# A metaformer block on one core: three small VectorE casts dropped, the table's zeros written in three pieces, and half of the query products moved ahead of the output projection

### What is the reference?

```python
x = x + conv(_ln_c(x))                       # attention, below
t = x.reshape(32, 256, 192)
t = t + ffn(_ln_t(t))                        # experts, below

# attention
xn = layernorm(x) * ln_gamma + ln_beta
q, k, v = split(xn @ w_qkv, 3)               # 12 heads of 16
q, k = relu(q) + 1e-6, relu(k) + 1e-6
kv = einsum('bhnwd,bhnwe->bhnde', k, v)      # one 16x16 per piece and head
kv = einsum('ij,bhjde->bhide', w_piece, kv)
out = einsum('bhnwd,bhnde->bhnwe', q, kv)
return out @ w_out + b_out

# experts
shared = (silu(xf @ Wg_s) * (xf @ Wu_s)) @ Wd_s
logits = xf @ W_router + expert_bias
top_vals, top_idx = top_k(logits, 2)
rw = softmax(top_vals)
routed = sum over the two experts e of rw * ((silu(xf @ Wg_r[e]) * (xf @ Wu_r[e])) @ Wd_r[e])
return shared + routed
```

### Which lines change?

- The two expert numbers of each token are no longer copied to f32 (`top_f`): the comparison `one_hot` reads them as integers.
- VectorE sums the places straight into `places`; `place_f` and both copies of `store_places` are gone. GpSimd makes the integer `place` itself, just ahead of its scatters.
- The zeros are written by three DMAs of the SyncE queue, one in each of the steps 0 to 2, from `xn2` (128 partitions, 24 runs of 432 elements in place of 96 partitions with 6 runs of 2304). The first `normalise2` waits for them, in place of the first `own_heads`.
- TensorE does `apply_q` of the first half before `project_out` and `transpose_x2`.

```diff
-ZERO_RUN = 6
+ZERO_RUN, ZERO_PARTS = 24, 3
...
-        zero_run = TABLE * ENTRY // (HALF * ZERO_RUN)
-        zero_u = kvbd[:, :, :, :].rearrange("p h i c -> p (h i c)")[:, 0:zero_run].bitcast(U32)
+        zero_run = TABLE * ENTRY // (P * ZERO_RUN)
+        zero_u = xn2[:, :, :].rearrange("p j c -> p (j c)")[:, 0:zero_run].bitcast(U32)
...
@@ sync, step_a
                 if parts(s, 1):
                     load_expert_part(s, 1)
+                if s.number() is not None and 0 <= s.number() < ZERO_PARTS:
+                    if s.number() == 0:
+                        sp.wait_ge(zero_made, 1)
+                    runs = slice(s.number() * ZERO_RUN // ZERO_PARTS, (s.number() + 1) * ZERO_RUN // ZERO_PARTS)
+                    sp.dma_start(table.rearrange("(p n q) o -> p n (q o)", p=P, n=ZERO_RUN)[:, runs, :],
+                                 zero_u.unsqueeze(1).to_broadcast([P, ZERO_RUN // ZERO_PARTS, zero_run])).then_inc(table_zero, 16)
...
@@ gpsimd, scatter
+                reach_alone(pool, pool_passed, (places_ok, s.n(k + 1)))
+                pool.tensor_copy(place[:, slot, :], places[:, bass.ds(s.linear(U, s.u + k), 1), :].rearrange("p o c -> p (o c)")).then_inc(place_ok, 1)
                 reach_alone(pool, pool_passed, (ids_ok, s.n(k + 1)), (place_ok, s.n(k + 1)))
...
@@ vector
-            def number_experts(s, k):
-                reach(dve, top_i_ok, s.n(k + 1))
-                reach(dve, hot_ok, s.n(k))
-                dve.tensor_copy(top_f[:, :, :], top_i[:, :, 0:2]).then_inc(top_f_ok, 1)
...
-                dve.tensor_tensor(hot[:, s.slot(k, 2), :, :, :].rearrange("p j k e -> p (j k) e"),
-                                  iota_e[:, :].unsqueeze(1).to_broadcast([P, 2 * J, E]),
-                                  top_f[:, :, :].rearrange("p j k -> p (j k)").unsqueeze(2).to_broadcast([P, 2 * J, E]),
+                dve.tensor_tensor(hot[:, s.slot(k, 2), :, :, :],
+                                  iota_e[:, :].unsqueeze(1).unsqueeze(1).to_broadcast([P, J, 2, E]),
+                                  top_i[:, :, 0:2].unsqueeze(3).to_broadcast([P, J, 2, E]),
                                   ALU.is_equal).then_inc(hot_ok, 1)
...
-                dve.tensor_reduce(place_f[:, :], hot_rank[:, :, :, :].rearrange("p j k e -> p (j k) e"), AX.X,
-                                  ALU.add).then_inc(place_f_ok, 1)
...
-                dve.tensor_copy(place[:, slot, :], place_f[:, :]).then_inc(place_ok, 1)
-                dve.tensor_copy(places[:, bass.ds(s.linear(U, s.u + k), 1), :].rearrange("p o c -> p (o c)"),
-                                place_f[:, :]).then_inc(places_ok, 1)
...
+                dve.tensor_reduce(places[:, bass.ds(s.linear(U, s.u + k), 1), :].rearrange("p o c -> p (o c)"), ranks,
+                                  AX.X, ALU.add).then_inc(places_ok, 1)
...
@@ scalar
-            act.wait_ge(zero_made, 1)
-            act.dma_start(table.rearrange("(p n q) o -> p n (q o)", p=HALF, n=ZERO_RUN),
-                          zero_u.unsqueeze(1).to_broadcast([HALF, ZERO_RUN, zero_run])).then_inc(table_zero, 16)
...
@@ tensor, step_a
-                                 (-1, mix_kv), (1, transpose_x), (-2, project_out), (-3, transpose_x2),
-                                 (-1, lambda s, k: apply_q(s, k, 0)), (-1, lambda s, k: apply_q(s, k, 1))):
+                                 (-1, mix_kv), (1, transpose_x), (-1, lambda s, k: apply_q(s, k, 0)),
+                                 (-2, project_out), (-3, transpose_x2), (-1, lambda s, k: apply_q(s, k, 1))):
```

More of the change, by code:

```diff
@@ L182, in metaformer @@
         top_i = sb("top_i", [P, J, 8], U32)
-        top_f = sb("top_f", [P, J, 2])
         hot = sb("hot", [P, 2, J, 2, E])
@@ L191, in metaformer @@
         hot_rank = sb("hot_rank", [P, J, 2, E])
-        place_f = sb("place_f", [P, J * 2])
         place = sb("place", [P, 2, J * 2], U32)
@@ L288, in metaformer @@
             sem, ("x2_ps_ok", "x2t_ok", "logit_ps_ok", "logit_ok", "top_ok", "top_i_ok", "gap_ok"))
[L289 to L292, removed]
+        hot_ok, taken_ok, taken_b_ok, sum_ok, so_far_ok = map(
+            sem, ("hot_ok", "taken_ok", "taken_b_ok", "sum_ok", "so_far_ok"))
+        rank_ps_ok, rank_ok, hot_rank_ok, place_ok, places_ok = map(
+            sem, ("rank_ps_ok", "rank_ok", "hot_rank_ok", "place_ok", "places_ok"))
         ids_ok = sem("ids_ok")
@@ L534, in scatter @@
                 if s.number() == -k:
-                    pool.wait_ge(table_zero, 16)
+                    pool.wait_ge(table_zero, 16 * ZERO_PARTS)
                 reach_alone(pool, pool_passed, (scattered[slot], s.linear(16 * 4 * 2, 16 * 4 * ((s.u + k) // 2))))
                 pool.tensor_scalar(ids[:, slot, :, :], ids[:, slot, :, :], 2 * TOK, 0, ALU.add, ALU.add).then_inc(ids_ok, 1)
+                reach_alone(pool, pool_passed, (places_ok, s.n(k + 1)))
+                pool.tensor_copy(place[:, slot, :], places[:, bass.ds(s.linear(U, s.u + k), 1), :].rearrange("p o c -> p (o c)")).then_inc(place_ok, 1)
                 reach_alone(pool, pool_passed, (ids_ok, s.n(k + 1)), (place_ok, s.n(k + 1)))
@@ L699, in own_heads @@
             def own_heads(s, k, h):
-                if s.number() == -k:
-                    dve.wait_ge(table_zero, 16)
                 reach(dve, mix_ok[h], s.n(k + 1))
@@ L745, in normalise2 @@
             def normalise2(s, k):
+                if s.number() == -k:
+                    dve.wait_ge(table_zero, 16 * ZERO_PARTS)
                 reach(dve, rstd2_ok, s.n(k + 1))
@@ L767, in experts @@
             def experts(s, k):
-                reach_alone(dve, dve_passed, (top_ok, s.n(k + 1)), (top_f_ok, s.n(k)))
+                reach_alone(dve, dve_passed, (top_ok, s.n(k + 1)), (hot_ok, s.n(k)))
                 for j in range(J):
@@ L777, in store_gap, with one_hot @@
                 dve.tensor_tensor(gap, top[:, :, 1], top[:, :, 0], ALU.subtract).then_inc(gap_ok, 1)
-            def number_experts(s, k):
+            def one_hot(s, k):
                 reach(dve, top_i_ok, s.n(k + 1))
-                reach(dve, hot_ok, s.n(k))
-                dve.tensor_copy(top_f[:, :, :], top_i[:, :, 0:2]).then_inc(top_f_ok, 1)
-            def one_hot(s, k):
-                reach(dve, top_f_ok, s.n(k + 1))
                 reach(dve, places_ok, s.n(k - 2 + 1))
                 reach(dve, taken_ok, s.n(k - 2 + 1))
-                dve.tensor_tensor(hot[:, s.slot(k, 2), :, :, :].rearrange("p j k e -> p (j k) e"),
-                                  iota_e[:, :].unsqueeze(1).to_broadcast([P, 2 * J, E]),
-                                  top_f[:, :, :].rearrange("p j k -> p (j k)").unsqueeze(2).to_broadcast([P, 2 * J, E]),
+                dve.tensor_tensor(hot[:, s.slot(k, 2), :, :, :],
+                                  iota_e[:, :].unsqueeze(1).unsqueeze(1).to_broadcast([P, J, 2, E]),
+                                  top_i[:, :, 0:2].unsqueeze(3).to_broadcast([P, J, 2, E]),
                                   ALU.is_equal).then_inc(hot_ok, 1)
@@ L803, in own_ranks @@
                 reach(dve, rank_ok, s.n(k + 1))
-                reach(dve, place_f_ok, s.n(k))
+                reach(dve, places_ok, s.n(k))
                 for j in range(J):
@@ L810, in sum_places @@
             def sum_places(s, k):
+                ranks = hot_rank[:, :, :, :].rearrange("p j k e -> p (j k) e")
                 reach(dve, hot_rank_ok, s.n(k + 1))
-                reach(dve, places_ok, s.n(k))
-                dve.tensor_reduce(place_f[:, :], hot_rank[:, :, :, :].rearrange("p j k e -> p (j k) e"), AX.X,
-                                  ALU.add).then_inc(place_f_ok, 1)
[L816 to L820, removed]
-                dve.tensor_copy(place[:, slot, :], place_f[:, :]).then_inc(place_ok, 1)
-                dve.tensor_copy(places[:, bass.ds(s.linear(U, s.u + k), 1), :].rearrange("p o c -> p (o c)"),
-                                place_f[:, :]).then_inc(places_ok, 1)
[L825 to L833, removed]
+                dve.tensor_reduce(places[:, bass.ds(s.linear(U, s.u + k), 1), :].rearrange("p o c -> p (o c)"), ranks,
+                                  AX.X, ALU.add).then_inc(places_ok, 1)
             def step_a(s):
@@ L837, in step_a @@
                     dve.wait_ge(small_in, 16 * 10)
-                for k, stage in ((-3, moments2), (-3, invert2), (-3, normalise2), (-5, store_gap), (-6, store_places_next),
+                for k, stage in ((-3, moments2), (-3, invert2), (-3, normalise2), (-5, store_gap),
                                  (1, statistics), (-2, split_o),
@@ L843, in step_a @@
                                  (-5, sum_places), (0, k_map), (-1, lambda s, k: own_heads(s, k, 1)),
-                                 (-4, number_experts), (-5, store_places_at_once), (1, split_x_low), (-4, one_hot),
+                                 (1, split_x_low), (-4, one_hot),
                                  (-2, residual), (-2, statistics2)):
```

### What does the profiler show before the change?

One profiled execution on the slowest core, in us unless ns is written; L12 is line 12 of the kernel. 1 busy time (PEld: TensorE's weight loads), 2 busy tenths in 40 slices (PEclk: granted clock), 3 DMA queues, 4 the chain that ended last, 5 costly groups with the idle time before them and its releaser, 6 DMA issues.

```text
span 1211.8 us, 31762 instructions
## 1 busy us (share of the span) xinstructions
PE 1060.7 (88%) x8745; PEld 929.6 (77%) x8746; DVE 884.1 (73%) x2367; ACT 572.7 (47%) x1346; POOL 611.5 (50%) x957
## 2 busy tenths in 40 slices
PE   0799888888888888559999999999999999999996
PEld 0576656566656665449989999899999999999995
DVE  2488999989898988856555555555555568989886
ACT  1687666667676665213333333333333334333332
POOL 2356777777777777642222222222222206666665
PEclk9899999999999999669999999999999999999998
DMA  7022121212121221212222222222222225555554
GB/s 226 27 69 81 60 72 59 69 62 74 58 68 58 81 70 48 80 45 68 66 68 68 68 64 68 68 65 68 67 65 68 68 77 154 163 163 164 162 158 121
DMA packets 108755, 103.31 MB, mean 85 GB/s; under 512 B 34849, under 2 KB 97378, under 8 KB 108130
## 3 DMA queue, kind: packets, MB, share of 16 engines
q1 hardware_dynamic: 91346, 65.91, 18.2%
q0 software_dynamic: 16768, 31.48, 9.4%
q10 hardware_dynamic: 592, 5.31, 1.3%
HBM read 61.94 MB, written 40.70 MB: 85 GB/s over the span
## 4 chain that ended last, share of the span: by engine, by line
PE 42%; issue 8%; POOL 6%; POOLq 1%; DMA 0%; DVE 0%; ACT 0%; DVEq 0%
PE bank L1084 24%; PE bank L1253 11%; POOL vx L602 5%; PE bank L1264 4%; PE bank L1231 3%; POOL tile_places L599 1%; DMA vx<-xn_rows,tile_ids 0%; POOL table L543 0%; DMA vx<-y_rows,tile_places 0%; POOLq L599 0%; POOLq L91 0%; POOLq L105 0%; POOLq L112 0%; POOLq L80 0%; DVE vx L945 0%
## 5 line engine op out<-in xcount | busy, mean ns | idle before, releaser
L586 POOL DMA_INDIRECT vx<-xn_rows,tile_ids x133 | 125.7, 945 | 325.1 <-DMA tile_ids<-table 195.0
L1062 ACT ACTIVATE oh<-bank 128x384 fp32r<-128x384 f32 x200 | 98.3, 491 | 322.8 <-PE bank L1264 322.8
L987 ACT ACTIVATE vx<-vs,piece 128x384 f32<-128x384 f32 x320 | 174.6, 604 | 71.8 <-PE bank L1127 71.7
L940 DVE TENSOR_TENSOR vx<-vx,bank 128x384 f32<-128x384 f32 x200 | 110.7, 553 | 126.3 <-ACT vx L1071 112.2
L1253 PE MATMUL bank<-wd,oh 128*128 (+1 forms) x600 | 176.7, 349 | 5.5 <-DVE ol L920 5.5
L1084 PE MATMUL bank<-wa_h,xh 128*128 (+1 forms) x400 | 153.6, 384 | 22.3 <-issue 22.3
L543 POOL DMA_INDIRECT table<-ids,place x128 | 128.4, 1003 | 87.3 <-DVE place L821 55.7
L602 POOL DMA_INDIRECT vx<-y_rows,tile_places x128 | 123.3, 964 | 67.5 <-POOL tile_places L599 46.0
L1071 ACT ACTIVATE vx<-bank 128x384 f32<-128x384 f32 x200 | 98.4, 492 | 97.1 <-PE bank L1084 91.5
L920 DVE TENSOR_TENSOR ol<-bank,oh 128x384 fp32r<-128x384 f32 x200 | 111.4, 557 | 40.3 <-ACT oh L1062 38.6
L952 DVE TENSOR_REDUCE vx<-bank 128x192 f32<-128x384 f32 x200 | 111.3, 557 | 39.6 <-PE bank L1253 39.6
(11 more groups left out here) (186 smaller groups left out, 2378.3 us busy)
## 6 DMA issues: line engine op xcount, KB each, us to landing
y_rows<-vx SPq DMA_DIRECT2D x136, 96.0 KB
xn_rows<-xn SPq DMA_DIRECT2D x32, 256.0 KB, 2.0
vx<-xn_rows SPq DMA_DIRECT2D x64, 128.0 KB
xin<-in_x_dram SPq DMA_DIRECT2D x32, 192.0 KB, 2.5
res_rows<-res SPq DMA_DIRECT2D x32, 192.0 KB
xin<-res_rows SPq DMA_DIRECT2D x64, 96.0 KB
out_dram<-vx SPq DMA_DIRECT2D x64, 96.0 KB
table<-kvbd ACTq DMA_DIRECT2D x1, 5184.0 KB, 23.0
```

The lines of the kernel that those rows point to most:

```text
L586: pool.indirect_dma_start(xg[:, slot, :], None, xn2_rows, bass.IndirectOffsetOnAxis(ap=tile_ids[:, slot:slot + 1], axis=0)).then_inc(xg_in ...
L987: ins = act.activation(vx[:, :, i, :], vs[:, :, :], ACT.Copy, scale=piece[:, i:i + 1])
```

### What were the times without the change?

| | |
|---|---|
| median of 3 runs | 1214.9 us (1213.65 to 1215.3) |
| profiled execution, time | 1213.67 us |
| profiled execution, span | 1211.8 us |
| PE, DVE, ACT, POOL busy, share of the span | 88%, 73%, 47%, 50% |

### What happened to the run time?

Change in run time: -2.5%.

The changed kernel takes 1184.09 us (median of 4 runs, 1183.41 to 1185.14) against 1214.28 us before on the same chip: a ratio of 0.9754, 95% interval 0.9737 to 0.9771, 30.2 us faster. The profiled execution spans 1182.2 us, before 1211.8.

The account below looks back on a forecast made before the run. A ring of waits, no engine alone, was taken to bound stage A at 14.0 us a step. From 1214.9 us, 27 for steps and 14 for the start came off, 1 was added: about 1174; predicted 1173 us, between 1155 and 1189.

Parts of the forecast that it names:

- the price of the zeros in three pieces: Zero writes beside steps 0 to 2, DMA engines nearly free: cost at most 1 or 2 us, entered as +1.
- the size of a step of stage A: Stage A: 14.0 us a step falls to 13.0, saving 27 us over 27 steps with scatters; perhaps 12.7 us.
- Main cause of the gain: Stage A's ring of waits: GpSimd's 1.9 us for VectorE's place and TensorE's 1.9 us for the next image's copy.
- The start: ScalarE's 16.4 us wait for the last small load should nearly go with the zeros later: 14 us saved.
- case for slower: 3072 smaller pieces delay weight loads and the norm's first wait, early `apply_q` waits 0.5 us a step: 1220 us; slower 0.02.
- VectorE loses 2.4 us a step: VectorE in stage A: removed work counted as 2.1 + 0.16 + 0.16 us a step, the cast and two others.
- GpSimd's list: GpSimd's own work per step: 14.0 - 1.9 - 0.4 (one-hot wait) + 0.45 (own copy), 12.2 to 12.5 us.
- the chain that was named: Stage A: transpose through ScalarE back to TensorE, whose wait there already exists, closes the step at about 13.0 us.
- The order of the query products: TensorE's list: the new order only moves work within it and is worth about nothing.

### Why was the prediction right, and where it was wrong?

The forecast was 1173 us in a range of 1155 to 1189; the kernel takes 1184.1. The direction held and the time lies in the range, 11 us above the likeliest case. One step, the price of the zeros in three pieces, accounts for 10 of those 11 us; the size of a step of stage A came out right by luck.

**Main cause of the gain, as forecast.** Before, GpSimd stood 1.9 us a step ahead of its scatters for a place that VectorE stored only in its next step, and TensorE stood 1.9 us a step for the copy that GpSimd makes after them. Now GpSimd makes the place itself, from sums that are ready long before. With that one part undone the kernel took 1207.5 us, 23.4 us more, and the step went from 13.49 back to 14.37 us. The clock was granted at 1.00 in both, so it has no part in that.

**The start, as forecast.** ScalarE waited 16.4 us for the last small load beside 5184 KB of zeros; 14 us were forecast and the first image's low half is 13.97 us earlier. The reason given, zeros out of the way, is about half of it: with all zeros at the start again, but in shorter runs from 128 partitions, the start was only 7.6 us later than in the changed kernel. The other 6.4 us belong to the new shape of the write and its earlier issue.

**The three pieces: the step that failed.** They were to "cost at most 1 or 2 us" beside steps 0 to 2. They cost 11 us. The forecast looked at how busy the DMA engines are and not at the buffer that the zeros are read from: it is the output of the second norm, so the first `normalise2` waited 6.9 us for the third piece. TensorE idled 6.2 us behind it, and its clock fell to 1.2 GHz (granted 0.50 from 62 to 75 us). Together they made these two steps 11 us longer, about 4 of them for the clock. With the zeros read from a buffer nobody waits for, and the same traffic, the kernel took 1173.8 us, 10.3 less. The forecast had this wait in its case for slower, without a price of its own.

**The cast: a wrong reading that cost nothing in the sum.** The 2.09 us of a cast of four numbers were taken for a cost that goes with it ("VectorE loses 2.4 us a step"). They were a wait for GpSimd's run of operations, and the low half of x, next in line, took it over: 0.75 us before, 1.86 us after. VectorE's busy time is 250.4 us in 280 us before and 248.0 after, that is 12.9 and 12.0 us a step, 1 us less and not 2.4. With the cast alone put back the kernel took 1185.8 us: under 2 us more. The sum escaped because it went by where the step would close, not by what was removed.

**The size of the step: right by luck.** The step before was read as 14.0 us, from a count of 80 scatters in 280 us; from image to image it is 14.45 us. The step after was put at 13.0 us and is 13.49. The two misses cancel: 0.96 us a step against 1.0 forecast, 25 us against 27. What was undersized is GpSimd's list, put at 12.2 to 12.5 us. Its place was to cost 0.45 us with its wait, and costs 0.19 us and a wait of 0.81. It also waits 0.54 us a step (11.3 us in 21 steps) for the one-hot, which stands in VectorE's list behind the blocked low half of x. Without that wait the list is 13.49 - 0.54 = 12.95 us.

**What closes the step: not the chain that was named.** The 13.0 us were put down to a chain from the transpose through ScalarE back to TensorE. No run shows it closing. With the place and the token numbers made ahead of the row counts the step was 13.19 us, and there GpSimd waited for other engines hardly at all (2.8 us in 280): its own list filled the step. With one of its six copies of v moved to ScalarE the step was 13.32 us; TensorE waited more for ScalarE (16.9 us in place of 4.1 at the weight loads), but GpSimd's five copies took as long as the six, 717 ns each in place of 605. In both, TensorE still waited for GpSimd's copy of the next image in each of 21 steps. So GpSimd's list, whose operations grow when VectorE's come between them, still sets the step. How far it could fall before ScalarE sets it stays open.

**The order of the query products, as forecast.** With the old order alone the kernel took 1184.9 us.

### What carries over to other kernels?

When a transfer is moved off the start, ask next who owns the buffer that it reads: the first writer waits for the last piece, and if TensorE stands idle behind it, as here for 6.2 us, the clock may be paid for too. A VectorE operation on four numbers with a mean of 2 us was a wait in disguise; removing it helps only if nothing behind it in the list can take the wait over. When work is moved off an engine, look whether its busy time fell: here five copies took as long as six. And measure a step from one operation to the same one a period later, not by dividing a stretch by a count.

### What did the runs show of the hardware?

A VectorE operation that reads two SBUF operands, or the small cast, stood in most steps while GpSimd ran its copies of v: the low half of x took 2.65 us where it takes 0.68 alone, and ended 0.55 us after GpSimd's last operation of the run; the block-diagonal kv, with one input in PSUM, stays at 1.74 to 1.75 us beside the same run. The Trainium skill, "SBUF — State Buffer", section "Who interferes with whom", says that a VectorE instruction with two SBUF inputs contends with a GpSimd instruction that reads SBUF, and that "Issue order, not op shape, decides who blocks"; the trace agrees with the first. The section also says of VectorE's two-port modes that whoever issues first has the pair "for the whole instruction". Here the length of the wait differs from that: VectorE stood for the rest of a run of several GpSimd instructions, of 0.6 to 1.4 us each (up to 3.7 us for the cast of the kernel before). In one step of four it was the other way round, as in these rows of the kernel after (VectorE, then GpSimd): VectorE had gone idle 0.15 us before the low half of x, which took 0.72 us in the middle of the run, and GpSimd's six copies took 3.90 in place of 3.39 us. Having been idle does not decide it: in another step VectorE had been idle for 0.55 us and its low half of x took 2.60 us.

```profile
285.04 0.72 DVE L683 TENSOR_TENSOR xl<-xt,xh 128x512 fp32r<-128x512 f32 x1 [0.15 <-ACT xh L962]
```

```profile
282.79 3.90 POOL L559 TENSOR_SCALAR vx<-vs,piece 128x384 f32<-128x384 f32 x6
```

What decides between the two was not tried.

TensorE idled from about 57.9 to 64.1 us. The granted clock fell to 0.50 between 61 and 62 us and stayed there until 75 us, although TensorE was busy for 10.66 of the last 11 us. The Trainium skill, "TensorE: Matmul & The Clock Gate", section "Part 1: The HAM clock gate", tells of these two levels and of the fall when TensorE is idle; the trace agrees with both.

A write of 5184 KB of zeros from 128 partitions in runs of 1728 bytes landed in 17.6 us, from 96 partitions in runs of 9216 bytes in 23.0 us; the runs were the shorter ones where it was faster. Whether partitions or run length made the difference was not separated.

The first of a step's four indirect DMAs of GpSimd starts 0.81 us after the operation ahead of it where that one wrote its input, and 0.57 us after it where both inputs were written over 1.5 us earlier; the others of the four start 0.30 us after each other's end. Between dependent arithmetic operations of GpSimd the same traces have gaps of 0.2 us.
